# First attention: reciprocals spread by a transfer, normalising on GpSimd, low halves on VectorE, one scores bank

### What does this kernel compute?

```python
x = x + _L0_attn_ref(_layernorm(x), w_q, w_k, w_v, w_o)     # 16 heads of 64; the change is here
x = x + _L0_ffn_ref(_layernorm(x), ...)                     # top 2 of 8 experts
x = x + _L1_attn_ref(_layernorm(x), ...)
x = x + _L1_ffn_ref(_layernorm(x), ...)

# in _L0_attn_ref
allowed = (same segment of 64) | (distance is a multiple of 4, at most 256)
attn = softmax(q @ k.T * 64 ** -0.5 + mask)
out = (attn @ v).reshape(B, S, H * Dh) @ w_o
```

### What was edited?

The scores have one bank instead of two, and the freed banks hold the FP32 probabilities (`probs`), which ScalarE now writes to PSUM; VectorE subtracts the high half from them there. The reciprocals are kept in FP32, written to a DRAM row (8 KB for four units) and read back by ScalarE's queue into all 128 partitions (`rec_all`, 1 MB for each half of a sequence, two halves a sequence). GpSimd normalises from it, one unit later than VectorE did. The products of the output projection are divided otherwise among the units: none at units 0 and 4.

```diff
-HEADS = (0, 4, 7, 10, 16), (0, 4, 8, 12, 16)
+HEADS = (0, 5, 10, 16), (0, 4, 10, 16)
-    prob = sb("prob", [P, 2, 512], FP32)
-    den, rec, r_parts = sb("den", [P, 32], FP32), sb("rec", [P, 32], FP32), sb("r_parts", [P, 2, 32], F16)
-    r_row = sb("r_row", [P, 2, 2, S], F16)
+    den, rec = sb("den", [P, 32], FP32), sb("rec", [P, 32], FP32)
+    rec_all = sb("rec_all", [P, 2, UNITS * S], FP32)
+    recs_dram = nc.dram_tensor("recs0", (2, UNITS * S), FP32, kind="Internal").ap()
-    work, scores, wide, aux, proj, route = banks[0:2], banks[2:4], *banks[4:8]
+    work, scores, probs, wide, proj, route = banks[0:2], banks[2], (banks[3], banks[5]), banks[4], *banks[6:8]
# SyncE
-        def move_rec(b, par, half):
...
+        def rec_to_dram(b, half):
+            sp.wait_ge(rec_ready[half], b + 1)
+            if b:
+                sp.wait_ge(rec_moved[half], 16 * b)
+            sp.dma_start(recs_dram[half:half + 1, :].rearrange("a (p n) -> (a p) n", p=64),
+                         rec[64 * half:64 * half + 64, :]).then_inc(rec_out[half], 16)
# GpSimd: low(b, u) at each unit goes, normalise comes
+        def normalise(b, par, k):
+            if k % 4 == 0:
+                pool.wait_ge(rec_moved[k // 4], 16 * (b + 1))
+                pool.wait_ge(num_ready, at(b, UNITS, k + 4))
+                if b:
+                    pool.wait_ge(proj_full, at(b, 2, k // 4 - 1))
+            c = k // 2
+            g.tensor_tensor(o[...], rec_all[:, k // 4, 512 * (k % 4):512 * (k % 4) + 512]..., num[...], ALU.mult
+                            ).then_inc(o_ready, 1)
...
-                if is_in(b, 0, B):
-                    low(b, u)
+                if u == 0 and is_in(b, 2, B + 2):
+                    normalise(b - 2, n, UNITS - 1)
+                if u and is_in(b, 1, B + 1):
+                    normalise(b - 1, 1 - n, u - 1)
# ScalarE
+            s.activation(probs[u % 2][:, :], scores[:, :], ACT.Exp, bias=mask[:, u:u + 1], scale=SM0)
...
+        def move_rec(b, half):
+            act.wait_ge(rec_out[half], 16 * (b + 1))
+            if b:
+                act.wait_ge(o_ready, UNITS * (b - 1) + 4 * half + 4)
+            act.dma_start(rec_all[:, half, :], recs_dram[half:half + 1, :].to_broadcast([P, UNITS * S])
+                          ).then_inc(rec_moved[half], 16)
...
+                if u == 7 and attends:
+                    move_rec(b, 0)
+                if u == 3 and is_in(b, 1, B + 1):
+                    move_rec(b - 1, 1)
# VectorE
+            d.reciprocal(rec[rows, :], den[rows, :]).then_inc(rec_ready[half], 1)
+        def low_prob(b, u):
+            dve.wait_ge(high_ready, at(b, UNITS, u + 1))
+            d.tensor_tensor(prob_l[:, u % 2, :], probs[u % 2][:, :], prob_h[:, u % 2, :], ALU.subtract).then_inc(low_ready, 1)
...
-                if before:
-                    normalise(b - 1, 1 - n, u)
+                if attends:
+                    low_prob(b, u)
-                if u == 2 and before:
+                if u == 1 and before:
                     reciprocals(b - 1, 1)
-                if u == 6 and attends:
+                if u == 5 and attends:
                     reciprocals(b, 0)
# TensorE
-            if past(b, 1) or u >= 2:
-                pe.wait_ge(high_ready, at(b, UNITS, u - 1))
-            bank = scores[u % 2]
+            if past(b, 1) or u >= 1:
+                pe.wait_ge(high_ready, at(b, UNITS, u))
+            bank = scores
...
-        def broadcast(b, par, k):
...
-                if u < 4:
-                    if second:
-                        project_out(b - 2, u + 4)
-                elif u > 4:
-                    if before:
-                        project_out(b - 1, u - 4)
+                if 1 <= u < 4 and second:
+                    project_out(b - 2, 1, u - 1)
+                if u > 4 and before:
+                    project_out(b - 1, 0, u - 5)
-                if u == 4 and before:
-                    project_out(b - 1, 0)
```

More of the change, by code:

```diff
@@ L125, in attention0 @@
     u_out = sb("u_out", [P, H0, D], FP32)
-    select = sb("select", [P, UNITS, P], BF16)
     mask = sb("mask", [P, UNITS], FP32)
@@ L183, in attention0 @@
     m_moved = [sem("m_moved_a"), sem("m_moved_b")]
-    den_moved, rec_done, rec_ready, rec_moved = (
-        [sem(f"{n}_{half}") for half in "ab"] for n in ("den_moved", "rec_done", "rec_ready", "rec_moved"))
-    bc_full, o_ready = sem("bc_full"), sem("o_ready")
+    den_moved, rec_ready, rec_out, rec_moved = (
+        [sem(f"{n}_{half}") for half in "ab"] for n in ("den_moved", "rec_ready", "rec_out", "rec_moved"))
+    o_ready = sem("o_ready")
     proj_full, x_updated = sem("proj_full"), sem("x_updated")
@@ L332, in body @@
             if before:
-                move_rec(b - 1, 1 - n, 1)
+                rec_to_dram(b - 1, 1)
             if follows:
@@ L341, in body @@
                 move_den(b, n, 0)
+                rec_to_dram(b, 0)
             if is_in(b, -1, B - 1):
                 move_m(b + 1, 1 - n)
-            if is_in(b, 0, B):
-                move_rec(b, n, 0)
         rows_to_dram(0, 0)
@@ L399, in _ @@
         pool.sem_inc(consts_ready, 1)
[L400 to L405, removed]
         def late_constants():
@@ L418, in late_constants @@
             pool.sem_inc(r_consts, 1)
-        def low(b, u):
-            pool.wait_ge(high_ready, at(b, UNITS, u + 1))
-            if past(b, 1) or u >= 2:
-                pool.wait_ge(pv_full, at(b, UNITS, u - 1))
-            g.tensor_tensor(prob_l[:, u % 2, :], prob[:, u % 2, :], prob_h[:, u % 2, :],
-                            ALU.subtract).then_inc(low_ready, 1)
+        def normalise(b, par, k):
[5 more added lines that the diff above has]
+            c = k // 2
+            g.tensor_tensor(o[:, :, 64 * c:64 * c + 64].rearrange("p h (k s j) -> p k s h j", k=2, s=2)[:, :, k % 2, :, :],
+                            rec_all[:, k // 4, 512 * (k % 4):512 * (k % 4) + 512].rearrange(
+                                "p (k h j) -> p k h j", k=2, h=H0),
+                            num[:, par, 2 * k:2 * k + 2, :].rearrange("p k (h j) -> p k h j", h=H0),
+                            ALU.mult).then_inc(o_ready, 1)
         def route_scale(i):
@@ L495, in exp, with exp_high @@
             if past(b, 1) or u >= 2:
+                act.wait_ge(low_ready, at(b, UNITS, u - 1))
+            s.activation(probs[u % 2][:, :], scores[:, :], ACT.Exp, bias=mask[:, u:u + 1], scale=SM0)
+        def exp_high(b, u):
+            if past(b, 1) or u >= 2:
                 act.wait_ge(pv_full, at(b, UNITS, u - 1))
-            s.activation(prob[:, u % 2, :], scores[u % 2][:, :], ACT.Exp, bias=mask[:, u:u + 1], scale=SM0)
-        def exp_high(b, u):
-            s.activation(prob_h[:, u % 2, :], scores[u % 2][:, :], ACT.Exp, bias=mask[:, u:u + 1],
+            s.activation(prob_h[:, u % 2, :], scores[:, :], ACT.Exp, bias=mask[:, u:u + 1],
                          scale=SM0).then_inc(high_ready, 1)
@@ L649, in reciprocals @@
             dve.wait_ge(den_moved[half], at(b, 16, 16))
[L650 to L669, removed]
+            if b:
+                dve.wait_ge(rec_out[half], 16 * b)
+            d.reciprocal(rec[rows, :], den[rows, :]).then_inc(rec_ready[half], 1)
+        def low_prob(b, u):
+            dve.wait_ge(high_ready, at(b, UNITS, u + 1))
+            d.tensor_tensor(prob_l[:, u % 2, :], probs[u % 2][:, :], prob_h[:, u % 2, :], ALU.subtract).then_inc(low_ready, 1)
         def residual(b):
@@ L915, in weigh, with project_out @@
             last.then_inc(pv_full, 1)
-        def broadcast(b, par, k):
[L919 to L938, removed]
+        def project_out(b, tile, part):
+            first, end = HEADS[tile][part:part + 2]
+            if part == 0:
+                if tile == 0 and past(b, 1):
+                    pe.wait_ge(x_updated, at(b, 1, 0))
+                if b == 0:
+                    pe.wait_ge(u_ready, 4)
                 pe.wait_ge(o_ready, at(b, UNITS, 4 + 4 * tile))
@@ L994, in body @@
                 beside(u, 0)
-                if before:
-                    broadcast(b - 1, 1 - n, u)
                 beside(u, 1)
```

### What does the profiler show before the change?

One profiled execution on the slowest core, in us unless ns is written; L12 is line 12 of the kernel. 1 busy time (PEld: TensorE's weight loads), 2 busy tenths in 40 slices (PEclk: granted clock), 3 DMA queues, 4 the chain that ended last, 5 costly groups with the idle time before them and its releaser, 6 DMA issues. The chain is left out here.

```text
span 1107.4 us, 25286 instructions
## 1 busy us (share of the span) xinstructions
PE 934.8 (84%) x9152; PEld 701.2 (63%) x9152; DVE 823.1 (74%) x1905; ACT 682.9 (62%) x1320; POOL 495.2 (45%) x610
## 2 busy tenths in 40 slices
PE   4888999999999899995158998892499999999787
PEld 3577899888888888984035665562145555555455
DVE  4676688888888878776147767773589888987396
ACT  3576667676666666751046666662167777777586
POOL 4353444655555564654511010013777677750142
PEclk9799999999999999997579999997569999999999
DMA  8242233222222122201232332111111111110012
GB/s 188 53 106 53 72 80 80 55 53 55 55 48 58 41 60 48 63 12 45 60 91 81 118 104 76 53 30 38 52 50 54 48 50 48 46 42 18 1 22 56
DMA packets 104613, 65.39 MB, mean 59 GB/s; under 512 B 17715, under 2 KB 100116, under 8 KB 104496
## 3 DMA queue, kind: packets, MB, share of 16 engines
q1 hardware_dynamic: 88128, 45.46, 16.6%
q0 software_dynamic: 5760, 13.02, 4.1%
q10 hardware_dynamic: 10608, 5.37, 1.7%
HBM read 29.43 MB, written 18.87 MB: 44 GB/s over the span
## 5 line engine op out<-in xcount | busy, mean ns | idle before, releaser
L425 POOL TENSOR_TENSOR prob_l<-prob,prob_h 128x512 f16<-128x512 f32 x128 | 148.1, 1157 | 209.3 <-ACT prob_h L501 168.1
L1634 ACT ACTIVATE prob<-bank 128x512 f32<-128x512 f32 x256 | 148.4, 610 | 54.6 <-PE bank L1838 54.6
L1723 DVE TENSOR_REDUCE stat<-bank 128x2 f32<-128x512 f32 x256 | 164.1, 684 | 15.7 <-PE bank L1848 13.7
L498 ACT ACTIVATE prob<-bank,mask 128x512 f32<-128x512 f32 x128 | 88.1, 688 | 82.9 <-PE bank L896 79.5
L941 PE MATMUL bank<-u_out,o 128*128 128x128 f32 x1024 | 135.7, 276 | 0.0
L632 DVE TENSOR_TENSOR q<-bank,q 128x512 f16<-128x512 f32 x128 | 87.8, 688 | 60.7 <-ACT q L489 60.6
L941 PEld LDWEIGHTS bank<-u_out,o 128*128 128x128 f32 x1024 | 124.2, 192 | 1.3
L896 PE MATMUL bank<-q,xk 128*128 128x256 f16 x768 | 105.5, 274 | 5.6 <-DMA q<-m_neg 5.6
L1133 POOL DMA_DIRECT2D expert_out<-y x24 | 17.9, 745 | 180.2 <-ACT y L1200 180.2
L1266 DVE TENSOR_TENSOR hidden<-bank,gate 128x512 f32<-128x512 f32 (+1 forms) x96 | 56.3, 600 | 55.3 <-ACT gate L1183 55.1
L666 DVE TENSOR_TENSOR o<-bank,num 128x512 f32<-128x512 f32 x128 | 87.5, 683 | 8.7 <-PE bank L926 8.0
(11 more groups left out here) (231 smaller groups left out, 2522.9 us busy)
## 6 DMA issues: line engine op xcount, KB each, us to landing
comb<-xs SPq DMA_DIRECT2D x128, 64.0 KB, 2.1
comb<-rows SPq DMA_DIRECT2D x128, 64.0 KB, 2.3
slots<-zeros ACTq DMA_DIRECT2D x5, 1024.0 KB, 6.0
x_raw<-slots SPq DMA_DIRECT2D x7, 640.0 KB, 5.3
w_raw<-in_w SPq DMA_DIRECT2D x8, 512.0 KB, 3.5
expert_out<-y POOLq DMA_DIRECT2D x16, 256.0 KB, 3.3
rows<-xs SPq DMA_DIRECT2D x64, 32.0 KB
w_raw<-in_w SPq DMA_DIRECT2D x32, 64.0 KB, 3.4
```

What stands on the lines that cost most here:

```text
L425: g.tensor_tensor(prob_l[:, u % 2, :], prob[:, u % 2, :], prob_h[:, u % 2, :], ALU.subtract).then_inc(low_ready, 1)
L498: s.activation(prob[:, u % 2, :], scores[u % 2][:, :], ACT.Exp, bias=mask[:, u:u + 1], scale=SM0)
L1634: s.activation(prob[:, h % (2 * PG1), :], scores[n % 3][:, :], ACT.Exp, scale=SM1).then_inc(prob_ready, 1)
L1723: d.tensor_reduce(stat[:, j % 2, h % PG1, h // PG1, :], bank_of("max", j, h)[:, :].rearrange("p (t k) -> p t k", t=2), AX.X, ALU.max).then ...
```

### How long did it take before?

| | before |
|---|---|
| median of 3 runs, us | 1113.38 (1111.77 to 1115.08) |
| profiled execution: own time / span, us | 1109.05 / 1107.4 |
| granted TensorE clock, mean | 0.938 |
| PE, DVE, ACT, POOL busy over the span | 84%, 74%, 62%, 45% |
| all transfers | 65.39 MB, 59 GB/s |

### Did it help?

Run time went up by 4.0%.

| | before | after |
|---|---|---|
| median, us | 1112.58 (1109.79 to 1115.08) | 1156.53 (1150.73 to 1158.73) |
| profiled execution: own time / span, us | 1109.05 / 1107.4 | 1158.73 / 1157.1 |
| PE, DVE, ACT, POOL busy, us | 934.8, 823.1, 682.9, 495.2 | 926.9, 836.3, 680.0, 505.5 |
| all transfers, MB | 65.39 | 98.89 |

The kernel is slower: ratio 1.0401, 95% interval 1.0368 to 1.0434, some 44 us. 1101 us was forecast.

What follows compares the result with a forecast made beforehand. The prediction took TensorE, busy 47.8 of 50 us, as the limit in the first attention. From 1113.4 us it took 28 for the products, added 10 for the bank and 6 for the end: 1101 us, range 1086 to 1121.

Steps and rivals of the forecast that it cites:

- the exchange between the two engines: First attention: VectorE swaps eight normalising products a sequence for eight similar subtractions; GpSimd swaps 1.16 us subtractions for same-size products, with room.
- The removed spreading products: TensorE's queue in the first attention: 0.22 us a pair, 8 pairs for each of 16 sequences, 28 us gained.
- The single scores bank: First attention: the next score waits for the second exponential, felt at unit 4; 0.6 us a sequence, 10 us lost.
- the slack of 0.8 us: Between the second exponential's end and the next score's start; 0.6 without the pair, enough for most units but not unit 4.
- The end of the stage: Last sequence: nothing hides its reciprocals' write of about 2.0 us and 6.0 us spread, replacing a 2 us move; 6 us lost.
- The way to the other side: First attention: 1 MB spreads delay maxima's transfer and hold key copies; with bank's wait 37 us lost, 1128 us; slower: chance 0.23.

### Why was the prediction wrong?

1101 us was forecast, with a range of 1086 to 1121, and a gain; 1156.5 us was measured against 1112.6, a loss of 44 us.

**The main cause: GpSimd's normalising products hold off VectorE.** The step that failed is one that the prediction put at nothing. It took the exchange between the two engines as even, since GpSimd had room and its products are about as long as the subtractions that they replace (1.27 against 1.16 us). It counted busy time and left out what one engine's instruction does to the other's. The products read two FP32 tensors of SBUF, and they often come two to four in a row once the spread reciprocals have landed. The old subtractions read two SBUF tensors too, and held a VectorE instruction where they met it (0.92 us instead of 0.19), but they came singly. While the products run, VectorE's small routing instructions on SBUF stand: a `tensor_tensor` of 128x32 elements went from 0.19 to 0.73 us in the mean, a `tensor_scalar` of 128x4 from 0.19 to 1.27 us, and four such lines from 12.1 to 41.2 us in all. VectorE's maxima and low halves of the queries queue behind them, and TensorE waits for those.

With the products replaced by memsets of the same length, all else as changed, the kernel took 1114.8 us instead of 1156.5, 42 us less (38 us, when each is set against the kernel before on its own chip). That the loss of 3.3 us a period sets in with the fifth sequence, where routing begins, fits it. The four lines alone are busy 28 us less with memsets. Over ten periods VectorE as a whole is busy 231.0 us with memsets and 266.9 us with products, for the same instructions, and the periods are 34.5 us shorter: the time of the held instructions is the size of the whole loss there. Why more instructions meet a product than met a subtraction, the products' place and their runs, was read from the traces and not tested alone.

The Trainium skill has the mechanism, in "SBUF — State Buffer", section "Who interferes with whom": VectorE and GpSimd share a pair of SBUF ports, taken as an exclusive lock for a whole instruction; a VectorE instruction with two SBUF inputs contends with a GpSimd instruction that reads SBUF, not with one that only writes it. The trace agrees: eleven 128x32 `chosen` that started during a product took 965 to 1098 ns, and eleven that started during a memset took 191 to 194 ns.

**The removed spreading products were worth far less than 28 us.** The prediction took TensorE as the limit of the whole stage from its 47.8 busy us of 50, and each removed pair as 0.22 us off the end. VectorE was busy 42.7 of 50 us as a mean, but 14.40 of 15 us in the half of a period with the maxima. There, it seems, TensorE follows VectorE, and a shorter list mostly waits longer. With nearly all of the products' columns taken out of the kernel before, and nothing else touched, TensorE's list was some 23 us shorter and 6.5 us went (4 to 10 by the interval). With 6.5 in place of 28 the forecast would have been 1123 us: a loss, and just outside the range, but 34 us short of the time measured. That TensorE waits for VectorE in that half is argued from the busy times and from its waits, which grew. In the changed kernel without the contention even less of a gain shows: with memsets a period takes 29.3 us against 29.4 before, though over ten periods VectorE is busy 231 us instead of 248 and TensorE 272 instead of 281. Two scores banks did not change that (1113.1 us), and another order in VectorE made it 14 us worse; what sets the period there stays open.

**The single scores bank was put too high.** 10 us were set down for it. In the kernel before, with one bank and nothing else changed, it cost 3 us (0.06 to 0.44%); in the changed kernel with memsets, going back to two banks, at the price of one bank for the probabilities, changed nothing that could be measured (1113.1 against 1114.8 us). The prediction feared that at unit 4 the slack of 0.8 us would be gone. In the changed kernel TensorE's scores waited for the second exponential once from 60 to 178 us, for 1.3 us, and not at all from 178 to 505 us.

**The end of the stage was put too low.** Forecast: 6 us for the longer road of the last reciprocals. From the last move of maxima to the last scatter it took 12.5 us more, 8.5 with memsets. The transfers themselves came as forecast, 5.4 us for a spread of 1 MB. Left out was that the last sequence's eight products on GpSimd, about 5 us for four, come behind them, and that TensorE's output products wait for these (7.4 us in the trace). This part is read from the trace and was not tested alone.

**The way to the other side named the right sign and the wrong mechanism.** It had the spreads delay the maxima's small transfer and hold GpSimd's copies of the keys. That transfer lands after 1.8 us in the median in both kernels, and with spreads of a quarter of the size the kernel still took 1148.2 us. It also put the period at some 26 us; it is 29.4.

The sum by what was measured, each run against the kernel before on its own chip: 6.5 us gained by the products, 38 lost by the contention, 3 by the bank in the old order, 8.5 by the end of the stage without contention. That makes 43 against 44 measured; the terms come from different kernels and profiled executions, so that they meet this closely is in part luck.

### What carries over to other kernels?

Before moving work from VectorE to GpSimd, or giving GpSimd another operand in SBUF, look at which VectorE instructions will run beside it: small ones with two SBUF inputs can each pay for a whole GpSimd instruction or a run of them (up to 4.14 us here for 0.19 us of work), and the price shows as longer VectorE instructions, so VectorE's own list of waits does not name it. Compare the duration of the same instruction between the kernels. Read the limit of a pipelined stage in stretches shorter than a period; here another engine was full for half of it, and work taken from the engine that is busiest over all was worth about a quarter of its length. To price a removal, shrink that work in the kernel as it stands first: a run with thin products, made first, would have cut 28 us to 6.5.

### What was not expected of the hardware?

A held VectorE instruction can stand through several GpSimd instructions that run back to back. A `tensor_scalar` of 128x4 elements took 2.51 us, through both of two products of 1.25 us, and a `tensor_tensor` of 128x32 took 4.14 us, through three. At other places instructions of 128x32 got in between two products and took 0.97 and 1.22 us; no run here shows what decides. And memsets, which leave the `tensor_tensor` `chosen` alone (197 ns), still hold a `tensor_scalar`: its mean was 452 ns beside them, against 188 ns before. The second agrees with the same section of the Trainium skill, by which `tensor_scalar` can run in a mode that takes both ports of the pair, and then contends with GpSimd.
